# Selected keys transposed in the spare columns of the probabilities' accumulator, in a three-branch attention kernel

### Which function is being tuned?

```python
q = concat([qn, rope(qr)])                                   # 16 heads, 512 x 96
k1 = concat([kn, rope(kr)])                                  # latent keys
o1 = attn(q, k1, v1, causal)
idx = sort(top_k(x @ W_imp, 128))
ks = rope((x[idx] @ Wsel_k));  o2 = attn(q, ks, vs)          # selected keys
kw = rope((x @ Wwin_k));       o3 = attn(q, kw, vw, window)  # window keys
o = g0 * o1 + g1 * o2 + g2 * o3
return o @ Wproj
```

### What was edited?

The selected keys' transpose leaves the bank `X`. It is written into the eighth block of `PT` (`ZT`), ahead of the transposes of the probabilities of t = 1, and ScalarE copies it to `ksT` after the two high copies of that tile. The second signal of these copies (`pT_hi`) is given after the keys' copy, and the scores of the next head's first tile wait for it. The window keys' transposes move ahead of the scores at t = 0, where the selected keys' transpose stood. A head has four uses of `X`.

```diff
+        ZT = PT[:, 7 * P:8 * P]
...
-            return 5 * p + ["sT", "kT", "qp", "kp", "qT"].index(kind)
+            return 4 * p + ["kT", "qp", "kp", "qT"].index(kind)
...
-            def take_hi(u, t, U):
+            def take_hi(u, t, U, keys=None):
...
                 for lo, n in ((0, n1), (4 * P, P + n3)):
-                    nc.scalar.activation(pT[par][:, 0, lo:lo + n], PT[:, lo:lo + n], ACT.Copy, scale=PSCALE).then_inc(s["pT_hi"], 1)
+                    last = nc.scalar.activation(pT[par][:, 0, lo:lo + n], PT[:, lo:lo + n], ACT.Copy, scale=PSCALE)
+                    if lo > 0 and keys is not None:
+                        last = copy(keys, ZT)
+                    last.then_inc(s["pT_hi"], 1)
...
                     if t == 0 and last < 2:
-                        evac(ksT[1 - p][:], X[:, 0:KEEP], xb + x_index(0, "sT"))
                         evac(kwT[1 - p][:], X[:, 0:T], xb + x_index(0, "kT"))
...
-                        take_hi(u + 1, (t + 1) % NT, U + t + 1)
+                        take_hi(u + 1, (t + 1) % NT, U + t + 1, ksT[1 - p][:] if t == 0 and last < 2 else None)
...
-            def turn_probs(u, t, U):
+            def turn_probs(u, t, U, keys=None):
                 pe.wait_ge(s["probs_ready"], U + 3)
                 pe.wait_ge(s["pT_sb"], U + 1)
...
+                if keys is not None:
+                    tp(ZT, kk[keys][:, 4, :], ident)
...
                     if last < 2 and t == 0:
-                        s_turn(1 - p, xb + x_index(0, "sT"), H + 1)
+                        k_turn(1 - p, xb + x_index(0, "kT"), H + 1)
...
                         if t == 1:
                             pe.wait_ge(s["x_evac"], xb + x_index(0, "kT") + 2)
+                            pe.wait_ge(s["pT_hi"], 2 * U + 4)
                         scores(u + 3, (t + 3) % NT, p if t < 1 else 1 - p, U + t + 3)
-                    if last < 2 and t == 0:
-                        k_turn(1 - p, xb + x_index(0, "kT"), H + 1)
                     if last < 2 or t < 3:
-                        turn_probs(u + 1, (t + 1) % NT, U + t + 1)
+                        turn_probs(u + 1, (t + 1) % NT, U + t + 1, 1 - p if t == 0 and last < 2 else None)
```

More of the change, by code:

```diff
@@ L211, in tower @@
         VBANK = [S[0][:, 0:512], S[0][:, 512:1024], S[1][:, 0:512], S[1][:, 512:1024]]
+        ZT = PT[:, 7 * P:8 * P]
         TBANK = [X[0:C, :], S[0][0:C, 0:512]]
         LEAD = ["cq", "k1", "qp0", "qp1", "sel", "kp0", "kp1", "qT0", "kT0", "sT0", "qT1"]
-        NX = (NH - 2) * 5 + 2 + len(LEAD)
+        NX = (NH - 2) * 4 + 1 + len(LEAD)
         def x_index(p, kind):
-            return 5 * p + ["sT", "kT", "qp", "kp", "qT"].index(kind)
+            return 4 * p + ["kT", "qp", "kp", "qT"].index(kind)
         def x_lead(kind):
@@ L402, in heads @@
                         split_values(1 - par, b, hp * 2 + (par + 1))
-                        rope_q(par, b, hp * 2 + (par + 2), xbase(b) + hp * 10 + x_index(par, "qp"))
-                        rope_k(par, b, hp * 2 + (par + 2), xbase(b) + hp * 10 + x_index(par, "kp"))
+                        rope_q(par, b, hp * 2 + (par + 2), xbase(b) + hp * 8 + x_index(par, "qp"))
+                        rope_k(par, b, hp * 2 + (par + 2), xbase(b) + hp * 8 + x_index(par, "kp"))
                         branch_sum(par, b, hp * 2 + par)
@@ L569, in heads @@
                     for p in range(2):
-                        turn(b, b * (NH * NT) + hp * 8 + p * NT, xbase(b) + hp * 10 + p * 5, p, 0)
+                        turn(b, b * (NH * NT) + hp * 8 + p * NT, xbase(b) + hp * 8 + p * 4, p, 0)
             def last_heads(b, nxt):
                 for p in range(2):
-                    turn(b, b * (NH * NT) + (NH - 2 + p) * NT, xbase(b) + (NH - 2 + p) * 5, p, 1 + p, nxt)
+                    turn(b, b * (NH * NT) + (NH - 2 + p) * NT, xbase(b) + (NH - 2 + p) * 4, p, 1 + p, nxt)
             with act.Fori(0, B - 1) as b:
@@ L1273, in heads @@
                     for p in range(2):
-                        turn(hp * 2 + p, b * NH + hp * 2 + p, xbase(b) + hp * 10 + p * 5, p, 0)
+                        turn(hp * 2 + p, b * NH + hp * 2 + p, xbase(b) + hp * 8 + p * 4, p, 0)
             pe.wait_ge(s["wqk_split"], 2)
@@ L1293, in _ @@
                 for p in range(2):
-                    turn(NH - 2 + p, b * NH + (NH - 2 + p), xbase(b) + (NH - 2 + p) * 5, p, 1 + p, b + 1, nxt)
+                    turn(NH - 2 + p, b * NH + (NH - 2 + p), xbase(b) + (NH - 2 + p) * 4, p, 1 + p, b + 1, nxt)
                 behind(b + 1, nxt, (b + 1) * NH, False)
@@ L1298, in _ @@
             for p in range(2):
-                turn(NH - 2 + p, B * NH - 2 + p, xbase(B - 1) + (NH - 2 + p) * 5, p, 1 + p)
+                turn(NH - 2 + p, B * NH - 2 + p, xbase(B - 1) + (NH - 2 + p) * 4, p, 1 + p)
             pe.wait_ge(s["osum_done"], B * NH + 2)
```

### What did one profiled run look like?

The page is one execution under the profiler, slowest core; times in us unless marked ns, Lnnn a source line. Parts: engine busy times, 40 slices in busy tenths (PEclk is TensorE's granted clock), DMA queues, the critical chain, the costliest instruction groups (busy, mean ns, idle before and its releaser), DMA issues.

```text
span 2051.7 us, 58496 instructions
## 1 busy us (share of the span) xinstructions
PE 1737.9 (85%) x18940; PEld 1410.1 (69%) x18940; DVE 1396.6 (68%) x4927; ACT 1362.0 (66%) x3528; POOL 1021.1 (50%) x1680
## 2 busy tenths in 40 slices
PE   0123499999999999999999999999999999999669
PEld 0011288878887888788877887788778887887522
DVE  4607577767776677667776777677757775777453
ACT  0022288867887788778877887688768886887333
POOL 6753455644555455445544564465445544564000
PEclk9956699999999999999999999999999999999569
DMA  4110000000000000000000000000000000000000
GB/s 83 23 19 0 26 1 0 0 15 0 0 0 14 0 0 0 14 0 0 0 14 0 0 0 14 0 0 0 14 0 0 0 3 1 0 0 0 1 3 19
DMA packets 22029, 13.54 MB, mean 7 GB/s; under 512 B 17448, under 2 KB 18472, under 8 KB 22000
## 3 DMA queue, kind: packets, MB, share of 16 engines
q1 hardware_dynamic: 18928, 10.03, 1.9%
q0 software_dynamic: 3072, 3.15, 0.9%
HBM read 6.34 MB, written 1.05 MB: 4 GB/s over the span
## 4 chain that ended last, share of the span: by engine, by line
PE 71%; DVE 10%; issue 7%; ACT 6%; POOL 2%; another core or an unknown queue 2%; ACTq 0%; DMA 0%; DVEq 0%; POOLq 0%; SPq 0%
PE PT L1158 13%; PE S L1148 11%; PE S L1150 8%; PE O L1173 7%; PE X L1078 6%; PE S L1149 5%; PE X L1105 4%; ACT big L481 3%; PE S L1221 3%; PE X L1098 3%; PE X L1087 3%; POOL big L328 2%; DVE S L824 2%; PE O L1268 2%
## 5 line engine op out<-in xcount | busy, mean ns | idle before, releaser
L481 ACT ACTIVATE big<-S,negm 128x128 f32<-128x128 f32 (+3 forms) x1536 | 577.4, 455 | 91.9 <-DVE negm L824 91.9
L834 DVE SCALAR_TENSOR_TENSOR big<-PT,big 128x384 f16<-128x384 f32 (+3 forms) x1024 | 476.4, 502 | 113.8 <-ACT big L492 109.5
L824 DVE CUSTOM_DVE_ANT_0 S<-S,mask_c 128x128 f32<-128x128 f32 (+3 forms) x1024 | 382.1, 414 | 236.5 <-PE S L1150 235.2
L492 ACT ACTIVATE big<-PT 128x384 f16<-128x384 f32 (+3 forms) x1024 | 405.4, 448 | 136.2 <-PE PT L1158 111.7
L1158 PE MATMUL PT<-cst,big 128*128 128x128 f32 x2688 | 383.5, 276 | 7.7 <-DVE big L834 7.3
L1148 PE MATMUL S<-k1T,qT 128*128 128x128 f32 (+3 forms) x1024 | 380.0, 453 | 1.1 <-ACT big L481 0.9
L1158 PEld LDWEIGHTS PT<-cst,big 128*128 128x128 f32 x2688 | 319.5, 142 | 40.3 <-DVE big L834 6.9
L1173 PEld LDWEIGHTS O<-vh,big 128*128 128x128 f16 x8064 | 277.8, 96 | 16.0 <-issue 7.9
L1173 PE MATMUL O<-vh,big 128*128 128x33 f16 x8064 | 282.6, 178 | 1.4 <-DVE big L834 1.4
L1150 PE MATMUL S<-kwT,qT 128*128 128x256 f32 (+1 forms) x1024 | 278.9, 354 | 0.0
L376 POOL TENSOR_TENSOR osum<-big 128x128 f32<-128x128 f32 x128 | 61.9, 484 | 435.5 <-DVE big L847 435.5
(11 more groups left out here) (268 smaller groups left out, 2584.3 us busy)
## 6 DMA issues: line engine op xcount, KB each, us to landing
lat_b<-lat_all SPq DMA_DIRECT2D x8, 448.0 KB, 2.8
xn_b<-xn_all SPq DMA_DIRECT2D x8, 128.0 KB, 2.5
xnT_b<-xnT_all SPq DMA_DIRECT2D x8, 128.0 KB, 2.2
out_dram<-h_all SPq DMA_DIRECT2D x8, 128.0 KB, 2.0
cst<-in_c_cst_dram SPq DMA_DIRECT2D x1, 608.0 KB, 4.4
big<-in_L_tok_token_emb_dram,idx POOLq DMA_INDIRECT x32
big<-in_L_tok_instr_emb_dram,idx POOLq DMA_INDIRECT x32
big<-in_L_tok_arg_emb_dram,idx POOLq DMA_INDIRECT x32
```

Of the source, the lines that this page charges most:

```text
L481: last = nc.scalar.activation(pr[par][:, lo:lo + n], S[par][:, lo:lo + n], ACT.Exp, bias=negm[par][:, k:k + 1], scale=-1.0)
L492: nc.scalar.activation(pT[par][:, 0, lo:lo + n], PT[:, lo:lo + n], ACT.Copy, scale=PSCALE).then_inc(s["pT_hi"], 1)
L824: last = v.tensor_tensor_reduce(out=z, in0=z, in1=m, scale=-1.0, scalar=3.0e38, op0=ALU.add, op1=ALU.min, accum_out=negm[par][:, k:k + 1])
L834: last = v.scalar_tensor_tensor(pT[par][:, 1, lo:lo + n], PT[:, lo:lo + n], PSCALE, pT[par][:, 0, lo:lo + n], ALU.mult, ALU.subtract)
```

### How fast was the old version?

| | us |
|---|---|
| time, median of 3 runs (lowest to highest) | 2053.29 (2050.95 to 2058.59) |
| profiled execution: its own time / its span | 2053.53 / 2051.7 |
| busy over the span: TensorE, VectorE, ScalarE, GpSimd | 1737.9, 1396.6, 1362.0, 1021.1 |
| busy in the window 700 to 900 us, of 200: TensorE, VectorE, ScalarE, GpSimd | 190.03, 144.75, 153.56, 106.81 |
| granted TensorE clock in that window | 0.99 |

### What was expected?

The prediction took TensorE as the head loop's limit, busy 190.0 of 200 us. A mean gain of 0.1 us in 120 heads gave 12 us less: 2041 us, between 2020 and 2060.

### What happened to the run time?

Run time went down by 1.6%.

The changed kernel takes 2021.7 us (median; 2019.46 to 2024.47), against 2055.13 us before in the same comparison (eight runs of each): a ratio of 0.9838, 95% interval 0.9828 to 0.9849. That is 33.4 us less, or 0.28 us in each of the 120 heads.

What follows compares the result with a forecast made beforehand.

Steps and rivals of the forecast that it cites:

- the wait that goes: Window keys' four transposes no longer wait behind the selected keys' copy in the shared bank: 27.3 us in 72 heads.
- what is lost again: Exponentials and query evacuation come 0.28 us later behind the probabilities' transposes; the key projection waits, leaving 0.2 us in even heads.
- the size of the gain: Over the 120 heads: 0.2 us gained in even heads, nothing in odd ones, a mean of 0.1 us, 12 us.
- the query projection's hold: The query projection, starting 0.2 us after the window keys' copy, isn't held any more because that copy ends earlier.
- The feared new wait: At the next scores: they wait for the selected keys' copy (0.28 us), now behind the two copies of the probabilities.
- The strongest way to the other side: Every head pays the 0.28 us copy at the next scores, 34 us against 27.3 removed: 2060 us; chance of slower 0.16.

Runs made afterwards that it cites:

- kernel with two copies: The changed kernel with the selected keys copied twice, first to a spare buffer without a reader, then to its place; 2033.53 us, ratio 0.9897.

### Why was the prediction right in its direction and too small?

The prediction was 2041 us, 12 us faster; the measured gain is 33.4 us.

**Main cause.** In the kernel before, TensorE's four transposes of the window keys stood second in a shared bank and waited, in 120 heads, until ScalarE had copied the selected keys out of it: 72.5 us as seen at the weight loads, which run ahead of the matmuls. With the selected keys in columns of their own nothing that counts takes this wait's place, and a head reaches its products with the values 0.42 us earlier; 0.18 us are given back before the key projection, since the exponentials in between now wait for VectorE's maxima. From head to head inside a batch this came to 23.6 us (120 distances), and to 7.4 us more in the seven steps from one batch to the next, whose first head had waited longest. That it is the own columns (with the later place that came with them) and not the order of the two transposes is shown twice: with only the order of the two transposes exchanged in the shared bank, the wait came back as 76.5 us before the other one (2052.88 us against 2056.21, no change), and with the own columns but the old order the kernel took 2014.55 us.

**Right: the wait that goes.** The forecast named it, and that freeing the window keys brings the following work forward. It also expected the heads to differ: it had the scores of t = 1 0.42 us earlier in every second head and 0.1 us in the others. Measured are 0.51 and 0.15 us.

**Wrong: what is lost again.** Here the forecast's mechanism failed. It took 0.28 us, the whole length of the selected keys' copy, off the gain at the scores, since the query evacuation (ScalarE's copy of the query projection out of the shared bank) would come so much later "in a stretch where ScalarE has no gap" and the key projection waits for it; 0.2 us in every second head and nothing in the others were left, a mean of 0.1 us. Measured at the key projection are 0.35 and 0.11 us, a mean of 0.24 us, so only 0.16 and 0.04 us were lost. And the copy isn't what took them. A copy of this size sets its successor back by only 0.16 us, and even that cost nothing: with the copy left out the kernel took 2021.5 us, the same as with it. The loss belongs to VectorE: in the changed kernel the exponentials start 0.04 us after its maxima, in 120 of 120 heads, where they had 0.36 us to spare before. With the copy out and the last maximum 0.13 us shorter they came 0.13 us sooner, and the kernel took 1997.41 us, 24 us less than with the copy out alone. In the profiled executions 15.5 us of the difference lie inside the batches, 0.13 us a head; 7.4 us lie between them, where TensorE's clock fell less often.

**Wrong: the size of the gain.** The forecast read the wait from the idle time at the matmuls, 27.3 us in 72 heads, and took the other heads as not waiting. At the weight loads these stood 0.32 us, and they now reach the values of t = 0 0.26 us earlier, the heads with such a row 0.56 us; what sets the two apart is the turn of the loop over pairs of heads, which the wait had covered. It also gave the first head of each batch the mean of the others, 0.1 us. Such a head waited longest (1.16 us in the one read), and the way from one batch to the next became about 1.05 us shorter.

**Right, but worth nothing: the query projection's hold.** It went from 0.62 to 0.31 us after the values. With the order alone changed it went too, and the key projection took the time back.

**The feared new wait.** The strongest way to the other side was that every head pays the copy at the next scores. The wait is there: 28.0 us at the matmuls, 48.2 us at the weight loads. But moving it behind two of the three products of the scores removed it without changing the time (2021.71 us). TensorE then stood 37.1 us at the transposes of the probabilities, where it had stood 6.7, and 41.3 us at the key projection, where it had stood 17.1. The key projection waits for the query evacuation in any case: its first weight load comes 0.24 us after that evacuation's end in the kernel before, in the changed one and in each of the six variants (medians).

**Stays open.** Whether the columns are needed or the later place of the selected keys' transpose and copy would do in the shared bank: the two changed together. And why the granted clock falls behind some of the waits between two batches and not behind others.

### What carries over to other kernels?

When two uses of one accumulator bank follow each other closely, the second waits for the first one's evacuation whatever their order; here a place of its own for one of them, with a later turn, took the wait away. Read TensorE's stalls at the weight loads and as distances between fixed points of the loop, not only as idle time at the matmuls, and read them for the loop's turn and for the first head of a batch apart. Before a difference in time is put down to a change, look whether the clock was the same in both. Before counting a new wait as a cost, look for the next point that is held by another engine: up to there it costs nothing, and a gain ends there as well.

### What did the runs show of the hardware?

A ScalarE copy of 128 x 128 from an accumulator bank lasts 0.28 us but delays the next activation by 0.16 us (kernel with two copies). An fp32 transpose of 128 x 128 is recorded with 272 to 273 ns, while five of them in a row take 0.71 us and seven 0.93 us: 0.11 us for each further one, at a granted clock of 0.99. Behind a stop of the weight loads of 2.08 us the granted clock was 0.50 in one kernel and 1.00 in another; in the first the way to the next batch took 30.6 to 30.9 us, in the second, where the clock didn't fall, 29.0 to 29.1 us.
